# Order of the output normalisation and projection in a one-layer audio tower, and a merged first load

## The diff under test

It replaces the two root batches by three root ranges and four factor ranges, drops the multiplication by the inverse sum (the softmax sum now enters the epsilon instead), and reorders VectorE, ScalarE, GpSimd and TensorE. The projection of block 0 starts from two pairs, its high-part matmuls come first, and the remaining transposes stand between these and the low-part matmuls. The last group is worked on with its 40 tokens, and tokens and patch weight come in one load.

```diff
-BATCHES = ((0, 3), (3, 6))
+ROOTS = ((0, 3), (3, 4), (4, NT))
+FACTORS = ((0, 2), (2, 3), (3, 4), (4, NT))
+        def live(g):
+            return min(GTOK, TOK - g * GTOK)
@@ SyncE
-            sp.dma_start(pt[:, :], xT).then_inc(ld_x, 16)
-            sp.dma_start(wcol[:, :], w_col).then_inc(ld_wcol, 16)
+            sp.dma_start(pt_wcol[:, :], xw).then_inc(ld_x, 16)
@@ GpSimd
-            for g in range(NG):
+            for g in range(NG - 1):
                 combine(g)
-            for b in range(2):
-                pool.wait_ge(rms_rdy, b + 1)
-                for T in range(*BATCHES[b]):
-                    normalize(T)
+            normalize(0)
+            normalize(1)
+            combine(NG - 1)
+            for T in range(2, NT):
+                normalize(T)
@@ ScalarE, after the loop over groups
+            rms_root(0)
             output(3)
+            sign_proj(6)
             scale_keys(4)
-            rms_root(0)
-            output(4)
-            scale_keys(5)
-            output(5)
             o_transposed(0)
             o_transposed(1)
             rms_root(1)
+            output(4)
+            abs_proj(6)
+            sign_proj(7)
+            scale_keys(5)
             o_transposed(2)
-            sign_abs_proj(6)
-            sign_abs_proj(7)
+            abs_proj(7)
+            output(5)
+            sign_proj(8)
+            rms_root(2)
             o_transposed(3)
-            sign_abs_proj(8)
+            abs_proj(8)
+            sign_proj(9)
             o_transposed(4)
-            o_transposed(5)
-            sign_abs_proj(9)
             z_root(0)
+            abs_proj(9)
             z_row(0)
             z_row(1)
+            o_transposed(5)
@@ VectorE
             for i in range(TT):
                 dve.wait_ge(h_mm, i + 1)
                 dve.tensor_tensor(h[:, i, :], h_acc[i], b_b[:, :], ALU.add).then_inc(h_ev, 1)
-                if i >= 1:
-                    token_stats(i - 1)
-            token_stats(TT - 1)
+                if i == 1:
+                    token_stats(0)
+            for i in range(1, TT):
+                token_stats(i)
             def mean_squares(b):
-                link(dve.scalar_tensor_tensor(sinv2[:, 0:m, :], si, 1.0 / RMSW / (1 - L_INIT) ** 2, si,
-                                              ALU.mult, ALU.mult))
...
-                link(dve.tensor_tensor(nx[:, b, 0:m].rearrange("p g j c -> p (g j) c"),
-                                       ms[:, g0:g0 + m].rearrange("p g j c -> p (g j) c"), s2, ALU.mult))
-                dve.tensor_scalar(nx[:, b, 0:m], nx[:, b, 0:m], RMS_EPS / (1 - L_INIT) ** 2, None,
-                                  ALU.add).then_inc(msq_rdy, 1)
+                link(dve.scalar_tensor_tensor(epss[:, w, :], s0, RMS_EPS / (1 - L_INIT) ** 2, s0, ALU.mult, ALU.mult))
...
+                dve.scalar_tensor_tensor(nx[:, w].rearrange("p g j c -> p (g j) c"),
+                                         ms[:, w].rearrange("p g j c -> p (g j) c"), 1.0 / RMSW / (1 - L_INIT) ** 2,
+                                         e2.to_broadcast([P, NHP * (w.stop - w.start), RMSW]),
+                                         ALU.mult, ALU.add).then_inc(msq_rdy, 1)
             def rms_factors(n):
-                link(dve.reciprocal(f, nt[:, b, 0:m]))
-                dve.tensor_tensor(f, f, sinv[:, g0:g0 + m, 0:NHP].unsqueeze(3).to_broadcast([P, m, NHP, RMSW]),
-                                  ALU.mult).then_inc(rms_rdy, 1)
+                dve.reciprocal(ny[:, w], nt[:, w]).then_inc(rms_rdy, 1)
             for g in range(NG):
-                if g == NG - 1:
-                    sums(g - 1)
...
             mean_squares(0)
+            sums(NG - 2)
+            rms_factors(0)
+            rms_factors(1)
             sums(NG - 1)
-            rms_factors(0)
             sum_squares(3)
-            sum_squares(4)
-            sum_squares(5)
             mean_squares(1)
             o_lo(0)
             o_lo(1)
-            rms_factors(1)
+            rms_factors(2)
+            sum_squares(4)
+            ternary_fc(0)
             o_lo(2)
-            ternary_fc(0)
+            residual(0)
+            sum_squares(5)
+            mean_squares(2)
+            residual_stats(0)
+            rms_factors(3)
             o_lo(3)
-            residual(0)
+            residual(1)
+            residual_stats(1)
+            z_vars(0)
             o_lo(4)
-            residual(1)
-            z_vars(0)
-            o_lo(5)
             z_factors(0)
             residual(2)
+            residual_stats(2)
             z_vars(1)
+            o_lo(5)
             z_factors(1)
             z_lo(0)
             z_lo(1)
+            residual(3)
             z_lo(2)
-            residual(3)
+            residual_stats(3)
@@ TensorE
             def project_out(i):
-                pe.wait_ge(otl_rdy, min(NT, -(-(i + 1) * P // (2 * GTOK))))
+                n_tiles = min(NT, -(-(i + 1) * P // (2 * GTOK)))
+                pe.wait_ge(ot_rdy, n_tiles)
                 if i >= 2:
                     pe.wait_ge(h1_rdy, i - 1)
                 for k in range(KD):
                     mm(wo_acc[i % 2], ot[:, k, t], wo_h[k][:, :], k == 0, False)
                     mm(wo_acc[i % 2], ot[:, k, t], wo_l[:, k, :], False, False)
+                if i == 0:
+                    transpose_a(NT - 1)
+                for T in {0: (2,), 1: (3,), 2: (4,), 3: (5,)}.get(i, ()):
+                    transpose_o(T)
+                pe.wait_ge(otl_rdy, n_tiles)
+                for k in range(KD):
                     last = mm(wo_acc[i % 2], otl[:, k, t], wo_h[k][:, :], False, k == KD - 1)
             keep_busy(4)
             apply(3)
+            keep_busy(6)
             transpose_a(4)
-            keep_busy(6)
+            transpose_o(0)
+            keep_busy(2)
+            transpose_o(1)
             apply(4)
-            transpose_a(5)
-            keep_busy(4)
+            pe.wait_ge(wol_rdy, KD)
+            project_out(0)
             apply(5)
-            keep_busy(2)
-            transpose_o(0)
-            transpose_o(1)
-            keep_busy(2)
-            pe.wait_ge(wol_rdy, KD)
-            transpose_o(2)
-            project_out(0)
-            transpose_o(3)
             project_out(1)
-            transpose_o(4)
-            transpose_o(5)
             project_out(2)
             project_out(3)
```

More of the change, by code:

```diff
@@ L62 @@
 RMSW = 8
-BATCHES = ((0, 3), (3, 6))
-BATCH_G = 6
+ROOTS = ((0, 3), (3, 4), (4, NT))
+FACTORS = ((0, 2), (2, 3), (3, 4), (4, NT))
 MASKED = -1.0e30
@@ L84, in rsqrt_guess, with audio_block @@
     return dve.tensor_scalar(y, y, -1.0, float(0x5F3759DF), ALU.mult, ALU.add)
-def audio_block(nc, xT, w_pos, w_col, b, lam, wqkv, wo, w_fc, w_proj, out):
+def audio_block(nc, w_pos, xw, b, lam, wqkv, wo, w_fc, w_proj, out):
     with ExitStack() as ctx:
@@ L127, in audio_block @@
         rk = at("rk", [P, NT], F32, region(24))
-        nx = at("nx", [P, 2, BATCH_G, NHP, RMSW], F32, region(1536))
-        nt = at("nt", [P, 2, BATCH_G, NHP, RMSW], F32, region(1536))
-        ny = at("ny", [P, 2, BATCH_G, NHP, RMSW], F32, region(1536))
+        nx = at("nx", [P, 2 * NT, NHP, RMSW], F32, region(1536))
+        nt = at("nt", [P, 2 * NT, NHP, RMSW], F32, region(1536))
+        ny = at("ny", [P, 2 * NT, NHP, RMSW], F32, region(1536))
         linv = at("linv", [P, TT], F32, region(20))
@@ L138, in audio_block @@
         mx = at("mx", [P, 2, NPAIR], F32, region(64))
-        ssum = at("ssum", [P, 2, NPAIR], F32, region(64))
-        sinv = at("sinv", [P, NG, NPAIR], F32, region(4 * NG * NPAIR))
-        sinv2 = at("sinv2", [P, BATCH_G, NHP], F32, region(96))
+        ssum = at("ssum", [P, NG, NPAIR], F32, region(4 * NG * NPAIR))
+        sinv = at("sinv", [P, 2, NHP], F32, region(32))
+        epss = at("epss", [P, 2 * NT, NHP], F32, region(192))
         ratio = at("ratio", [P, 3, NHP], F32, region(48))
@@ L190, in audio_block @@
         rw = region(18432)
-        pt = at("pt", [P, TOK], F32, rw)
-        wcol = at("wcol", [P, D], F32, rw + 2560)
+        pt_wcol = at("pt_wcol", [P, TOK + D], F32, rw)
+        pt, wcol = pt_wcol[:, 0:TOK], pt_wcol[:, TOK:]
         wpos = at("wpos", [P, KD, FW], F32, rw + 4608)
@@ L224, in audio_block @@
         abs_acc = (bank[3][:, 0:1], bank[3][:, 0:1])
-        ld_x, ld_wpos, ld_wcol = sem("ld_x"), sem("ld_wpos"), sem("ld_wcol")
+        ld_x, ld_wpos = sem("ld_x"), sem("ld_wpos")
         ld_lam, ld_b, ld_wo = sem("ld_lam"), sem("ld_b"), sem("ld_wo")
@@ L257, in audio_block @@
         abs_rdy, ab_rdy, ab_mm = sem("abs_rdy"), sem("ab_rdy"), sem("ab_mm")
-        thr_rdy, sign_rdy = sem("thr_rdy"), sem("sign_rdy")
+        thr_rdy, sign_rdy, sgnp_rdy = sem("thr_rdy"), sem("sign_rdy"), sem("sgnp_rdy")
         qfc_rdy, qfcp_rdy, qproj_rdy = sem("qfc_rdy"), sem("qfcp_rdy"), sem("qproj_rdy")
@@ L303, in heads_major, with span, part_of @@
```

(98 more changed lines are left out.)

## The program it belongs to

```python
h = einsum('bnp,dp->bnd', patches, W) + b                 # 640 x 128 by 128 x 512
x = layernorm(h); q, k, v = x @ wq.T, x @ wk.T, x @ wv.T  # q, k: 1024 wide, v: 512
attn = softmax(q k / 8 + causal)                          # 16 maps of 10 x 10 per batch
attn = attn[:, :8] - attn[:, 8:] * lmbda
o = attn @ v
o = o * rsqrt(mean(o * o over 8 values) + 1e-6) * (1 - L_INIT)
h = h + o @ wo.T
y = layernorm(h)
h = h + square(relu(y @ ternarize(w_fc).T)) @ ternarize(w_proj).T   # 1280 hidden
```

## Baseline

| | before |
|---|---|
| median of 3 runs | 157.16 us (156.42 to 158.79) |
| the profiled execution | 158.16 us, span in the trace 156.4 us |
| TensorE busy, matmuls | 144.6 us (92%) |
| VectorE busy | 109.4 us (70%) |
| ScalarE busy | 83.1 us (53%) |
| GpSimd busy | 63.5 us (41%) |
| chain that ended last | PE 59%, DVE 27%, ACT 6%, DMA 3%, issue 2% |

### One profiled run, no edit

One profiled execution on the slowest core, in us unless ns is written; L12 is line 12 of the kernel. 1 busy time (PEld: TensorE's weight loads), 2 busy tenths in 40 slices (PEclk: granted clock), 3 DMA queues, 4 the chain that ended last, 5 costly groups with the idle time before them and its releaser, 6 DMA issues.

```text
span 156.4 us, 3384 instructions
## 1 busy us (share of the span) xinstructions
PE 144.6 (92%) x1323; PEld 112.8 (72%) x1329; DVE 109.4 (70%) x226; ACT 83.1 (53%) x176; POOL 63.5 (41%) x87
## 2 busy tenths in 40 slices
PE   7799999999999998899969699998999899999993
PEld 6548999998868877777857488876566666644482
DVE  0169881736678999799996995987997999511131
ACT  3200333348886978879768576464589763320000
POOL 7800000049500345333354759990266995430000
PEclk9999999999999999999999999999999999999999
DMA  5899999729500000000000000000000000011111
GB/s 164 200 414 412 412 314 349 309 52 411 213 0 4 0 6 0 4 0 4 0 6 0 0 4 0 2 0 0 0 4 0 0 2 0 4 67 67 67 67 67
DMA packets 4047, 14.18 MB, mean 91 GB/s; under 512 B 576, under 2 KB 832, under 8 KB 3648
## 3 DMA queue, kind: packets, MB, share of 16 engines
q1 hardware_dynamic: 4032, 13.98, 24.3%
HBM read 12.67 MB, written 1.31 MB: 89 GB/s over the span
## 4 chain that ended last, share of the span: by engine, by line
PE 59%; DVE 27%; ACT 6%; DMA 3%; issue 2%; POOL 1%; SPq 1%; ACTq 0%; POOLq 0%
PE bank L910 39%; PE o_ps L910 15%; DVE e L735 4%; DVE ssum L740 4%; DVE mx L732 4%; DMA wcol<-w_col 3%; DVE kt L714 2%; DVE ms L748 2%; PE bank L1054 2%; DVE sinv L741 1%; DVE squ L870 1%; DVE v L717 1%; PE bank L1038 1%; ACT qt L501 1%; DVE bnst L786 1%
## 5 line engine op out<-in xcount | busy, mean ns | idle before, releaser
L439 POOL TENSOR_TENSOR gl<-squ,gh 128x384 f16<-128x384 f32 (+1 forms) x20 | 18.8, 955 | 14.9 <-ACT gh L568 13.8
L910 PE MATMUL bank<-zth,qfc 128*128 128x256 f16 (+2 forms) x84 | 22.2, 293 | 1.1 <-DVE ztl L779 1.0
L910 PE MATMUL bank<-ztl,qfc 128*128 128x256 f16 (+2 forms) x84 | 22.3, 293 | 0.0
L910 PE MATMUL o_ps<-qproj,gh 128*128 128x512 f16 (+1 forms) x60 | 19.6, 344 | 0.0
L910 PE MATMUL o_ps<-qproj,gl 128*128 128x512 f16 (+1 forms) x60 | 19.5, 343 | 0.0
L910 PE MATMUL bank<-wc,wqkv_s 128*128 128x129 f32 x160 | 19.3, 274 | 0.0
L910 PEld LDWEIGHTS bank<-wc,wqkv_s 128*128 128x128 f32 x160 | 18.7, 191 | 0.6 <-issue 0.5
L385 POOL TENSOR_TENSOR e<-e,ratio 128x240 f32<-128x240 f32 x11 | 6.4, 586 | 27.8 <-DVE ratio L742 25.8
L481 ACT ACTIVATE mt<-bank 128x258 f32<-128x258 f32 x10 | 3.9, 386 | 21.0 <-PE bank L910 21.0
L621 ACT ACTIVATE rel<-bank 128x384 f32<-128x384 f32 (+1 forms) x20 | 8.7, 433 | 10.5 <-PE bank L910 10.5
L910 PE MATMUL bank<-kt,qt 64*60 64x60 f32 x352 | 12.0, 218 | 1.6 <-issue 0.8
(11 more groups left out here) (151 smaller groups left out, 351.2 us busy)
## 6 DMA issues: line engine op xcount, KB each, us to landing
wqkv_s<-wqkv SPq DMA_DIRECT2D x10, 512.0 KB, 10.1
fc_raw<-w_fc SPq DMA_DIRECT2D x4, 640.0 KB, 6.1
proj_raw<-w_proj SPq DMA_DIRECT2D x2, 1280.0 KB, 7.8
wo_s<-wo SPq DMA_DIRECT2D x1, 1024.0 KB, 14.7
out<-orow SPq DMA_DIRECT2D x4, 256.0 KB, 2.0
pt<-xT SPq DMA_DIRECT2D x1, 320.0 KB, 3.1
wpos<-w_pos SPq DMA_DIRECT2D x1, 258.0 KB, 2.8
wcol<-w_col SPq DMA_DIRECT2D x1, 256.0 KB, 4.7
```

Source lines behind the costliest of these rows:

```text
L439: pool.tensor_tensor(gl[:, c, t0 * P:t1 * P], squ[k % 3][:, 0:(t1 - t0) * P], gh[:, c, t0 * P:t1 * P], ALU.subtract).then_inc(gl_rdy, 1)
L910: return pe.matmul(o, l, r, start=start, stop=stop, skip_group_check=True)
```

## On the chip

Change in run time: -2.7%.

| | before | after |
|---|---|---|
| median of 10 runs | 156.94 us (156.26 to 159.08) | 152.6 us (152.25 to 153.13) |
| ratio, 95% interval | | 0.9732 (0.9713 to 0.975) |
| the profiled execution | 158.16 us, span 156.4 us | 152.68 us, span 150.9 us |

The kernel became 4.3 us faster. The two spans differ by 5.5 us, because the profiled execution of before was itself 1.2 us over its median; why is seen in the experiments.

What follows compares the result with a forecast made beforehand. TensorE was taken to set the end from about 90 us on, its start set by a serial chain. Gains of 4.2 - 2 + 0.6 + 0.3, or 3.1 us, less a few tenths for waits, gave 154.3 us, between 152.9 and 156.0.

Steps and rivals of the forecast that it cites:

- the term of the merged load: Start of kernel: one load in place of two lets the token matmuls start 0.3 us earlier, by estimate.
- projection starts earlier: Ahead of the output projection: earlier root and shorter normalisation bring its start from 90.40 to near 86.2 us, 4.2 us earlier.
- work moved into the blocks: Inside the projection: last transposition, last application and four output transposes, where two transposes were, give back about 2 us.
- residual ahead of the last low part: VectorE's residual of block 3, put ahead of the last low part, takes 0.6 us off the chain at 108 us.
- waits between engines: Across the changed kernel: a few tenths of the 3.1 us expected to be lost to waits between engines.
- The path ahead of the projection: Serial chain: table load 1.28 us, reciprocal 1.36 us, GpSimd pass 3.14 us; first projection matmul at 90.40 us awaits third pair.
- The way to the other side: Projection blocks: late factors, three TensorE stalls of 2 us each, end about 160 us; slower by over 2% given 0.04.

## Review

### Why the forecast had the direction right and the size too small

The main cause of the 4.3 us is that the output projection starts earlier and TensorE then doesn't wait in it. From the subtraction of the maximum of group 9 to the first projection matmul it took 14.68 us before (90.40 - 75.72) and 10.04 us after (83.46 - 73.42): 4.64 us, of which 1.44 us go back to work that now lies inside the projection. The net 3.2 us agree with the 3.3 us between the kernel before with the merged load alone (155.86 us) and the changed kernel (152.6 us). With the projection starting from three pairs again, and the rest as changed, the kernel took 157.5 us, so without this order nothing of the gain is left (the other engines were laid out for it, and TensorE then waited 1.41 us for ScalarE and 1.02 us for GpSimd). With the last group's sums and combination put back ahead of the first normalisations it took 154.4 us, and the projection started 1.03 us later. With that start from three pairs but the earlier root kept, it took 14.53 us (88.00 - 73.47) from group 9 to the first projection matmul, nearly the 14.68 us of before: the earlier root alone brings almost nothing in that order. The start from two pairs with the old root was not run. The second cause is the merged load: alone, in the kernel before, it brought 1.03 us (155.86 us against 156.89 us); taken out of the changed kernel it cost 0.7 us.

The forecast was 154.3 us, 2.9 us faster than 157.16 us, and 152.9 us as its lower end; 152.6 us came. The step that failed most is the term of the merged load, put at 0.3 us, which measured 1.03 us; with that alone put right, the forecast would have been about 153.6 us and its lower end about 152.2 us. Term by term:

| Term | Forecast, us | Measured, us | From |
|---|---|---|---|
| projection starts earlier | -4.2 | -4.64 | two traces, from group 9 on |
| work moved into the blocks | +2.0 | +1.44 | 16.88 us before, 18.32 us after, first projection matmul to the eviction of the last transposed tile (`zth`) |
| residual ahead of the last low part | -0.6 | 0.0 | two traces, see below |
| one load for two | -0.3 | -1.03 | the merged load alone |
| from folding to group 9 | none | -0.24 | 63.35 us before, 63.11 us after, from the first matmul of the weight folding to the subtraction of the maximum of group 9 |
| waits between engines | a few tenths | none seen | chain of waits after |
| sum | -3.1, less waits | -4.47 | device: -4.3 |

- The load was the worst-sized term. The forecast said that the token matmuls waited 4.71 us for the weight; that is the time from the issue of the load at 1.63 us to its landing at 6.33 us, and TensorE stood idle for only 0.83 us of it. From there it put 0.3 us on the merged load without a row for it, though the trace of before already bounded it: the tokens had landed when ScalarE took them at 4.32 us, and the idle 0.83 us could go. The 256 KB more in one load cost 0.7 us (320 KB in 3.1 us, 576 KB in 3.8 us), while the load on its own took 4.7 us from a later issue. Token matmuls started at 6.3 to 6.6 us with two loads and at 5.2 to 5.5 us with one.
  The Trainium skill, "DMA: Bandwidth & Descriptors", section "Anatomy of one DMA — SWDGE (gpsimd) path", gives a load a fixed part and a part by its bytes, at 436 GB/s; an estimate by that page is 0.6 us for the 256 KB. The trace is near it, with its 0.7 us; the page's fit is for loads issued by GpSimd, these were issued by SyncE, and no run here isolates a fixed part.
- The path ahead of the projection was told wrongly. The forecast had it run through the GpSimd pass of 3.14 us to the third normalised pair. That pass was over at 88.75 us, but the third pair's transposes began at 89.92 us: TensorE stood idle for 1.06 us until VectorE had made the low part of the first pair, whose place in PSUM they take, and VectorE made it behind the second batch's mean squares, a pass of 1.15 us among them. The change cures this too, because VectorE now makes the low parts of the first two pairs ahead of the root work of pairs 4 and 5, and the first projection matmuls no longer wait for a low part; the forecast didn't name it.
- The work given back was counted as the last transposition, the application and four output transposes, less the two that had been there. In fact three pairs' transposes (3, 4 and 5) lay between the blocks before, so only pair 2 was added: 0.44 + 0.61 + 0.44 us, or 1.49 us by the chain of waits. (The chain of before has five blocks of 12 matmuls, not the four that the forecast named; no term hangs on it.)
- The start of the projection came 0.4 us earlier than forecast. The forecast put the root near 81.5 us by the clock of the trace before; in the trace after it was over at 78.47 us, which is 80.77 us by that clock (group 9 comes 2.30 us earlier). The table load of 1.28 us ran beside the mean squares: it began at 76.82 us, when they were only being made (77.02 us). After that the path left the root: normalisation waited for GpSimd's combination of group 9.
- The residual of block 3 did leave the chain: from the last `zth` to the first squaring of the feed-forward half (`squ`) 2.89 us became 2.63 us, no longer bound by VectorE but by the matmuls and ScalarE ahead of it. But by the next group of feed-forward matmuls on the chain both kernels stand at 7.49 us from that `zth` (114.77 - 107.28 and 109.27 - 101.78). The 0.26 us went at one small VectorE pass, `lx`, which began that much earlier and took 0.56 us instead of 0.29 us: in both kernels it ends 5.3 us after that `zth`, as does the GpSimd pass beside it (5.29 us). So it looks held by GpSimd, though no run tests that. The forecast should have followed the saving further than one instruction.
- The way to the other side, stalls in each block because VectorE slows beside GpSimd, did not happen. VectorE does slow: a pass over 8 elements that ran beside GpSimd took 0.52 us, one over 12 elements with GpSimd idle 0.16 us. But the factors came early enough, and the chain lies on TensorE from 80.93 to 101.76 us.
- Three of the four terms erred to the same side (0.44, 0.56 and 0.73 us), as did the waits set aside, for which no row was given; the residual erred by 0.6 us to the other. That the sum missed by no more than 1.4 us owes something to this offset.

The rows of `lx` and of the GpSimd pass beside it, the kernel before and then the kernel after:

```profile
111.66 0.91 POOL L439 TENSOR_TENSOR gl<-squ,gh 128x384 f16<-128x384 f32 x1 [5.99 <-ACT gh L568]
...
112.30 0.29 DVE L791 TENSOR_SCALAR lx<-stat 128x2 f32<-128x2 f32 x1
```

```profile
106.16 0.91 POOL L447 TENSOR_TENSOR gl<-squ,gh 128x384 f16<-128x384 f32 x1 [3.17 <-ACT gh L581]
...
106.54 0.56 DVE L810 TENSOR_SCALAR lx<-stat 128x2 f32<-128x2 f32 x1
```

The spans alone would have misled here: they put 2.06 us on the start (folding at 12.37 us before, at 10.31 us after), because the profiled execution of before ran its token matmuls at the slow pace (0.85 us from one weight load to the next) up to 9.2 us. With two loads in the changed kernel the pace was 0.43 us from 6.8 us on. The granted clock reads 1.00, the level of 2.4 GHz, in every one of these stretches; that row doesn't show the difference, only the spacing does. The Trainium skill, "TensorE: Matmul & The Clock Gate", section "Part 1: The HAM clock gate", says that the moment at which the pace doubles varies from run to run of one kernel. The traces agree: two executions whose programs are the same up to there, the changed kernel and the one with the last group's sums put first, took 3.31 us and 2.74 us for the six token matmuls.

### What to carry to other kernels

Where a serial chain of small steps stands ahead of a long stretch of matmuls, feed that stretch with the first finished parts and put the remaining transposes between its matmuls; but lay out every engine for it, since one engine's order alone can cost the whole gain (157.5 us against 152.6 us). Ask which wait ahead of that stretch ended last: here it was for a low part on VectorE (1.06 us), not for the normalisation. Size a merged load by when the consumer was idle and by when each part landed, not by the issue that is saved. When two traces are subtracted, compare the profiled execution with its kernel's median first, and start the comparison behind any stretch in which one execution went at another pace.

### What the runs showed of the hardware that was not expected

- A table load of ScalarE (1.28 us) doesn't wait for the input of the function that it serves: it began at 76.82 us, while that input was finished by an instruction that began at 77.02 us.
- Idle time of TensorE of 0.90 and 1.23 us right before the token matmuls left them at the quick pace (2.81 us for six), while 0.83 us in another execution stood before slow ones (4.35 us).
